# An attention step's input transpose and projections two steps ahead, with a new order of the shared PSUM banks

**Trace summary.** The page is one execution under the profiler, slowest core; times in us unless marked ns, Lnnn a source line. Parts: engine busy times, 40 slices in busy tenths (PEclk is TensorE's granted clock), DMA queues, the critical chain, the costliest instruction groups (busy, mean ns, idle before and its releaser), DMA issues.

```text
span 727.5 us, 13930 instructions
## 1 busy us (share of the span) xinstructions
PE 641.5 (88%) x4196; PEld 475.5 (65%) x4196; DVE 544.3 (75%) x1852; ACT 508.4 (70%) x1415; POOL 312.6 (43%) x326
## 2 busy tenths in 40 slices
PE   5886898788998999887889999999878889999996
PEld 5452775566766777665766676767656666767774
DVE  2869358979878778678877877867787887787764
ACT  1512566787687787776678678788578777868863
POOL 2476056635634515435653451532553465154100
PEclk9989689999999999999999999999999999999999
DMA  8700300998992400600000000000000000000000
GB/s 209 188 1 0 117 1 0 233 121 175 201 126 69 180 2 0 232 2 1 1 1 1 1 1 2 1 1 1 1 2 4 5 1 5 6 0 5 5 2 7
DMA packets 26903, 34.81 MB, mean 48 GB/s; under 512 B 4800, under 2 KB 15424, under 8 KB 26832
## 3 DMA queue, kind: packets, MB, share of 16 engines
q1 hardware_dynamic: 21552, 25.01, 10.8%
q10 hardware_dynamic: 5280, 8.93, 9.6%
HBM read 25.03 MB, written 8.91 MB: 47 GB/s over the span
## 4 chain that ended last, share of the span: by engine, by line
PE 50%; ACT 20%; DVE 15%; issue 13%; DMA 1%; POOL 0%; ACTq 0%; DVEq 0%; SPq 0%; POOLq 0%
PE bank L1095 41%; PE bank L1267 7%; ACT probs L627 6%; ACT q_ones L609 4%; ACT q_stack L610 4%; DVE probs L929 3%; ACT probs_t L641 2%; DVE o_t L966 1%; ACT q_n L600 1%; PE bank L1307 1%; DVE k_split L887 1%; ACT o_t L618 1%; DVE values L880 1%; DMA x_res<-in_x 1%; DVE sumsq L872 1%
## 5 line engine op out<-in xcount | busy, mean ns | idle before, releaser
L929 DVE CUSTOM_DVE_ANT_0 probs<-bank,bias,neg_null 128x128 f32<-128x128 f32 (+3 forms) x384 | 203.1, 548 | 101.4 <-PE bank L1095 96.2
L627 ACT ACTIVATE probs<-probs,neg_max 128x128 f32<-128x128 f32 (+3 forms) x384 | 216.6, 570 | 63.0 <-DVE neg_max L929 61.6
L641 ACT COPY probs_t<-bank 128x512 f32<-128x512 f32 (+2 forms) x216 | 111.7, 519 | 69.4 <-PE bank L1267 69.0
L1095 PE MATMUL bank<-keys,q_stack 128*128 128x128 f32 (+3 forms) x384 | 156.9, 420 | 0.0
L1267 PE MATMUL bank<-ident,probs 128*128 128x128 f32 x960 | 153.9, 275 | 2.9 <-ACT probs_t L641 2.6
L1095 PE MATMUL bank<-probs_t,values 128*64 128x256 f32 x960 | 125.9, 391 | 12.4 <-DVE o_t L966 10.0
L1267 PEld LDWEIGHTS bank<-ident,probs 128*128 128x128 f32 x960 | 116.7, 141 | 21.5 <-issue 4.5
L1095 PE MATMUL bank<-keys,q_ones 128*128 128x128 f32 (+3 forms) x384 | 121.0, 326 | 0.0
L492 POOL COPY r_b<-r_denom 128x512 f32<-128x512 f32 x48 | 29.4, 612 | 193.2 <-DVE null_w L958 193.2
L472 POOL TENSOR_TENSOR r_norm<-sumsq,norm_power 128x9 f32<-128x9 f32 (+1 forms) x48 | 82.9, 1727 | 62.0 <-DVE sumsq L873 61.1
L1095 PEld LDWEIGHTS bank<-probs_t,values 128*64 128x64 f32 x960 | 61.4, 137 | 50.0 <-issue 20.9
(11 more groups left out here) (146 smaller groups left out, 963.2 us busy)
## 6 DMA issues: line engine op xcount, KB each, us to landing
rel_bias<-m_bias ACTq DMA_DIRECT2D x2, 4096.0 KB, 46.5
bias<-rel_bias SPq DMA_DIRECT2D x2, 4096.0 KB, 14.6
bias<-in_attn_bias SPq DMA_DIRECT2D x1, 4096.0 KB, 32.3
bias<-in_attn_bias SPq DMA_DIRECT2D x1, 3072.0 KB, 27.9
bias<-in_attn_bias SPq DMA_DIRECT2D x1, 2048.0 KB, 9.6
w_q<-in_w_q SPq DMA_DIRECT2D x1, 1536.0 KB, 7.4
bias<-in_attn_bias SPq DMA_DIRECT2D x1, 1024.0 KB, 10.0
x_res<-in_x SPq DMA_DIRECT2D x2, 256.0 KB, 5.3
```

Of the source, the lines that this page charges most:

```text
L627: act.activation(probs[:, i % RING, cols], probs[:, i % RING, cols], ACT.Exp, bias=neg_max[:, s % BATCH, h:h + 1], scale=-1.0, accum_out=s ...
L641: act.copy(probs_t[:, i % T_RING, 0:n * w], probs_t_bank[i % 2][:, 0:n * w]).then_inc(copied_scalar, 1)
L929: dve.tensor_tensor_reduce(probs[:, i % RING, cols], scores_ps[i % 2][:, cols], part[:, h, :], -1.0, neg_null[:, s % BATCH, h:h + 1], ALU. ...
L1095: return pe.matmul(to, stationary, moving, start=start, stop=stop, skip_group_check=True)
```

**Old kernel.**

| | before |
|---|---|
| median of 3 runs | 728.53 us (727.65 to 729.74) |
| the profiled execution's own time | 729.32 us |
| its span in the profile | 727.5 us |
| TensorE matmuls busy | 641.5 us (88%) |
| VectorE busy | 544.3 us (75%) |
| ScalarE busy | 508.4 us (70%) |
| GpSimd busy | 312.6 us (43%) |
| chain that ended last | PE 50%, ACT 20%, DVE 15%, issue 13%, DMA 1% |

**Reference program.**

```python
def attention(x, mask, g, Wq, Wkv, null_kv, bias, null_bias, Wout, g_out):
    xn = ln(x, g)
    q = (xn @ Wq).reshape(b, n, 16, 64).transpose(0, 2, 1, 3)
    k, v = split(xn @ Wkv)                       # 64 columns each, shared by the heads
    k, v = concat([null_kv[0], k]), concat([null_kv[1], v])
    q, k = l2norm(q) * q_scale, l2norm(k) * k_scale      # second and third layer only
    sim = einsum("bhid,bjd->bhij", q, k) * scale + concat([null_bias, bias])
    sim = where(causal | ~mask, -big, sim)
    out = einsum("bhij,bjd->bhid", softmax(sim), v).transpose(0, 2, 1, 3).reshape(b, n, 1024)
    return ln(out @ Wout, g_out)

x = x + experts(x)
for l in range(3):
    x = x + attention(x, ...)                    # float32 throughout
```

**Modification.** The step's tables are rewritten. The input transpose, the three projections and the copies behind them (`input_t`, `project_kvn`, `project_q`, `raw_queries`, `keys_values`) go to heads 13 to 15 and now serve step s+2 instead of s+1; the statistics and the norm of the input serve step s+3. The query sums of squares stand at heads 0 and 1, the query transposes at heads 7, 9, 11 and 12 instead of 12 to 15. The widened reciprocals move to heads 2 and 6, the normalization to 4 and 8, the keys to 7 and 8, and the null weights' transpose and the output projection both to head 9. The waits that guard `misc[0]` and `misc[1]` follow the new order. GpSimd takes the first norms ahead of the spreading of the reciprocals. The second block's projections are made before the loop. Wide and narrow steps get the same tables.

```diff
--- before.py
+++ after.py
@@ -73,16 +73,18 @@
 
 
 
-TENSOR_AT_WIDE = dict(input_t=1, project_kvn=2, project_q=(3, 5), r_wide=(5, 7), null_weights_t=8,
-                      project_output=10, keys_t=10, queries_t=(13, 14, 15, 15))
-TENSOR_AT_NARROW = dict(input_t=0, project_kvn=2, project_q=(2, 4), r_wide=(6, 7), null_weights_t=8,
-                        project_output=10, keys_t=8, queries_t=(12, 13, 14, 15))
-SCALAR_AT_WIDE = dict(input_t=0, raw_queries=(3, 5), r_wide=(5, 7), queries_t=(13, 13, 15, 15))
-SCALAR_AT_NARROW = dict(input_t=0, raw_queries=(3, 5), r_wide=(6, 7), queries_t=(12, 13, 14, 15))
-VECTOR_AT_WIDE = dict(keys_values=2, normalize=(6, 8), query_squares=(4, 6), split_keys=10, null_weights_t=9, keys_t=10,
-                      output_stats=11, input_stats=12, null_scores=14, add_output=15, input_norm=13)
-VECTOR_AT_NARROW = dict(keys_values=3, normalize=(7, 8), query_squares=(4, 6), split_keys=7, null_weights_t=8, keys_t=10,
-                        output_stats=12, input_stats=13, null_scores=14, add_output=15, input_norm=14)
+TENSOR_AT_WIDE = dict(null_outputs=2, r_wide=(2, 6), keys_t=7, queries_t=(7, 9, 11, 12), null_weights_t=9,
+                      project_output=9, input_t=13, project_kvn=14, project_q=(14, 15))
+TENSOR_AT_NARROW = dict(null_outputs=2, r_wide=(2, 6), keys_t=7, queries_t=(7, 9, 11, 12), null_weights_t=9,
+                        project_output=9, input_t=13, project_kvn=14, project_q=(14, 15))
+SCALAR_AT_WIDE = dict(r_wide=(2, 6), queries_t=(7, 9, 11, 12), input_t=13, raw_queries=(15, 15))
+SCALAR_AT_NARROW = dict(r_wide=(2, 6), queries_t=(7, 9, 11, 12), input_t=13, raw_queries=(15, 15))
+VECTOR_AT_WIDE = dict(null_outputs=4, query_squares=(0, 1), normalize=(4, 8), split_keys=5, keys_t=8,
+                      null_weights_t=9, null_scores=10, output_stats=11, input_stats=12, add_output=13,
+                      input_norm=14, keys_values=15)
+VECTOR_AT_NARROW = dict(null_outputs=4, query_squares=(0, 1), normalize=(4, 8), split_keys=5, keys_t=8,
+                        null_weights_t=9, null_scores=10, output_stats=11, input_stats=12, add_output=13,
+                        input_norm=14, keys_values=15)
 
 
 def at(h, where):
...
@@ -462,14 +468,16 @@
                 pool.wait_ge(y_var_ready, n.count(1, 1))
                 pool.tensor_tensor(y_rstd[:], y_var[:], rsqrt_power[:, 0:1], ALU.pow).then_inc(y_rstd_ready, 1)
 
-            def queries(m, half):
+            def norms(m, half):
 
                 a, b = (0, 1 + HALF) if half == 0 else (1 + HALF, 1 + HEADS)
-                h0, h1 = half * HALF, (half + 1) * HALF
-
                 pool.wait_ge(sumsq_ready, m.count(2, half + 1))
                 power = pick(norm_power, m.of_layer())[:, a:b]
                 pool.tensor_tensor(r_norm[:, a:b], sumsq[:, a:b], power, ALU.pow).then_inc(norm_ready, 1)
+
+            def queries(m, half):
+
+                h0, h1 = half * HALF, (half + 1) * HALF
                 pool.wait_ge(norm_ready, m.count(2, half + 1))
                 pool.tensor_tensor(q_n[:, h0:h1, :], q_raw[:, h0:h1, :],
                                    r_norm[:, 1 + h0:1 + h1].unsqueeze(2).to_broadcast([P, HALF, DH]),
@@ -501,23 +509,28 @@
                                    ).then_inc(bias_ready, 1)
 
             def step(layer, s):
-                m, after = Step(layer, s + 1), Step(layer, s + 2)
+                m, after = Step(layer, s + 1), Step(layer, s + 3)
+                if m.exists():
+                    norms(m, 0)
                 if s >= 1:
                     spread_reciprocals(Step(layer, s - 1), 1)
                 if m.exists():
-                    for half in range(2):
-                        queries(m, half)
+                    queries(m, 0)
+                    norms(m, 1)
+                    queries(m, 1)
                 if s >= 1:
                     output_rstd(Step(layer, s - 1))
                 if after.exists():
                     input_rstd(after)
+                spread_reciprocals(Step(layer, s), 0)
                 if layer == 0 and s % 2 == 1 and s // 2 + 1 < ROWS:
                     causal(s // 2 + 1)
-                spread_reciprocals(Step(layer, s), 0)
 
             input_rstd(Step(None, 1))
             for half in range(2):
+                norms(Step(None, 0), half)
                 queries(Step(None, 0), half)
+            input_rstd(Step(0, 2))
             masked = pool.to_reg(-BIG)
             causal(0)
             for s in range(BEFORE_LOOP):
@@ -653,10 +666,13 @@
             leaky_slope(CHUNKS + 4)
             for g in range(GROUPS):
                 queries_t(first, g)
+            input_t(Step(0, 1))
+            for half in range(2):
+                raw_queries(Step(0, 1), half)
 
             def step(layer, s):
                 places = SCALAR_AT_WIDE if lot(lots_of(s)[0])[1] == 1 else SCALAR_AT_NARROW
-                m, before = Step(layer, s + 1), Step(layer, s - 1)
+                m, following, before = Step(layer, s + 1), Step(layer, s + 2), Step(layer, s - 1)
                 for i, k, h in heads_of(s):
                     if k == lot(i)[0]:
                         for j in due(i, T_LAG):
@@ -668,14 +684,14 @@
                     if layer * STEPS + s >= 1:
                         for half in at(h, places["r_wide"]):
                             reciprocals_wide(before, half)
-                    if not m.exists():
-                        continue
-                    if h == places["input_t"]:
-                        input_t(m)
-                    for half in at(h, places["raw_queries"]):
-                        raw_queries(m, half)
-                    for g in at(h, places["queries_t"]):
-                        queries_t(m, g)
+                    if m.exists():
+                        for g in at(h, places["queries_t"]):
+                            queries_t(m, g)
+                    if following.exists():
+                        if h == places["input_t"]:
+                            input_t(following)
+                        for half in at(h, places["raw_queries"]):
+                            raw_queries(following, half)
 
             def spread_relative(l):
 
...
@@ -900,7 +916,7 @@
                 t = m.c % STEPS // BATCH
                 dve.wait_ge(k_t_ps, m.count(1, 1))
                 if m.c >= STEPS:
-                    dve.wait_ge(scores_ready, m.count(HEADS, -HEADS))
+                    dve.wait_ge(scores_ready, m.count_before(HEADS))
                 b, cols = m.c % BATCH, slice(P * t, P * (t + 1))
                 link(dve.tensor_copy(keys[:, b, :, cols],
                                      misc[1][:, 0:2 * P].rearrange("p (i c) -> p i c", i=2)))
@@ -1017,16 +1033,20 @@
             times_weights(PAIRS)
             times_weights(PAIRS + 1)
             input_norm(Step(None, 1))
+            input_stats(Step(0, 2))
             keys_t(first)
             for j in range(PAIRS + 2, 2 * PAIRS):
                 times_weights(j)
             null_scores(first)
             for s in range(STEPS // 2, STEPS):
                 add_experts(s)
+            keys_values(Step(0, 1))
+            input_norm(Step(0, 2))
 
             def step(layer, s):
                 places = VECTOR_AT_WIDE if lot(lots_of(s)[0])[1] == 1 else VECTOR_AT_NARROW
-                m, after, before = Step(layer, s + 1), Step(layer, s + 2), Step(layer, s - 1)
+                m, following, after = Step(layer, s + 1), Step(layer, s + 2), Step(layer, s + 3)
+                before = Step(layer, s - 1)
                 for i, k, h in heads_of(s):
                     if k == lot(i)[0]:
                         logits(layer, i)
...
@@ -1199,11 +1219,13 @@
             def input_t(m):
                 pe.wait_ge(xn_ready, m.count(1, 1))
                 if m.layer is not None:
-                    pe.wait_ge(q_ready, m.count(GROUPS, 0))
+                    pe.wait_ge(q_ready, m.count(GROUPS, -1))
                 pe.transpose(misc[0][:, 0:P], xn[:], ident[:]).then_inc(xn_t_ps, 1)
 
             def project_kvn(m):
                 pe.wait_ge(xn_t_sb, m.count(1, 1))
+                if m.layer is not None:
+                    pe.wait_ge(q_ready, m.count(GROUPS, 0))
                 mm(misc[1][:, 0:PROJ], xn_t[:], pick(w_kvn, m.of_layer())).then_inc(kvn_ps, 1)
 
             def project_q(m, half):
@@ -1227,16 +1249,18 @@
 
             def queries_t(m, g, before):
                 pe.wait_ge(q_low, m.count(2, g // 2 + 1))
-                if g >= 2:
+                if g == 1:
+                    pe.wait_ge(keys_ready, m.count(1, 1))
+                elif g == 3 or g == 2 and before is None:
                     pe.wait_ge(q_ready, m.count(GROUPS, g - 1))
-                elif g == 1:
-                    pe.wait_ge(keys_ready, m.count(1, 1))
+                elif g == 2:
+                    pe.wait_ge(y_sb_ready, before.count(1, 1))
                 elif before is None:
                     pe.wait_ge(q_sq_sb, m.count(2, 1))
```

(50 more changed lines are left out.)

**After the run.** Change in run time: +26.6%.

The changed kernel took 922.34 us (median of 4 runs, 920.55 to 926.08) against 729.13 us for the kernel before in the same session: a ratio of 1.266, with a 95% interval of 1.2605 to 1.2707. It is slower by 193 us. The profiled execution took 921.22 us, with a span of 919.4 us.

A forecast was written before the change was run, and what follows sets the result against it. In-order TensorE was taken to set the pace, waiting only some 50 us in the attention loop. From 728.5 us, 24.7 us of waits removed and 9.7 and 1.5 us added gave 715.0 us, 703 to 730 us in 8 cases of 10.

The forecast's parts named there:

- the first transpose of a step: Input transpose, first in a step: its 7.4 us wait for ScalarE to empty the last query bank goes.
- the product with the values: Its 8.9 us wait for the previous step's normalization goes, as that moves from head 6 or 7 to head 4.
- half of the query transposes' 9.6 us: Query transposes, spread over heads 7 to 12, should save half of their 9.6 us of waits, 4.8 us.
- VectorE's copy of the null weights: At head 9, between null weights' transpose and output projection: 15.2 us of waits in place of 5.5 us, 9.7 us more.
- the third group: Query group at head 11 needs the output copied away; with GpSimd's low halves it may cost another 1.5 us.
- the low halves of the queries: GpSimd's low halves at head 7 of the narrowest steps; with the query group at head 11, another 1.5 us.
- The wait of the projection for the scaled copy of the input: Kv projection at head 14, still close behind the scaled copy: half of its 7.2 us wait counted as removed.
- The rival for a slower kernel: VectorE lags; TensorE waits 1.8 us at heads 9 to 11 in 23 steps: about 739.7 us; slower by over 0.3%: 0.18.

**Why the prediction was wrong.**

**The measured cause.** The change put the users of two shared PSUM banks, `misc[0]` and `misc[1]`, so close together in TensorE's fixed order that TensorE stood at them for much longer, and the waits also lowered its clock. The kernel went from 729 to 922 us, where 715 us had been predicted. Of the 191.9 us between the two profiled spans, 94.6 us are more idle time on TensorE and 97.3 us are the same 4196 matmuls at a lower clock (mean granted clock 0.970 before, 0.854 after). Two handovers carry most of it. One is ScalarE's copy of the widened reciprocals (the reciprocals of the softmax sums, spread over the columns of their heads) out of `misc[1]`: with it moved from head 6 to head 5 the kernel took 858.6 us. The other is VectorE's copy of the projected output out of `misc[0]`: with it moved from head 11 to head 9 the kernel took 838.5 us. With both it took 775.3 us. Two table numbers give back 147 of the 193 us.

**What was right.** The prediction said that the first transpose of a step would no longer wait for the last query bank (7.4 us), nor the product with the values for the normalization (8.9 us), and that half of the query transposes' 9.6 us would go. All three waits are gone from the list of the changed kernel, 25.9 us.

**A term that came out near, in part by luck.** For VectorE's copy of the null weights, between their transpose and the output projection at head 9, the prediction put 15.2 us, and 13.4 us were measured. It had worked this out from 1.56 us of VectorE work, and left out the copy of the keys ahead of their mask row, 0.40 us in the trace of the kernel before. And the wait depended on the stop before it: with the reciprocals copied a head earlier, when TensorE stood for less time at head 7, it was 23.1 us.

**The missing term.** The sum has no term for the keys' transpose at head 7 behind the widened reciprocals at head 6. Both use `misc[1]`, and ScalarE must empty it in between. The prediction doesn't say where that copy stands in ScalarE's list. It stands behind the exponentials of its own lot (one or two heads), which wait for VectorE's logits, and these stand behind VectorE's split of the keys. TensorE waited 67.0 us at this place, 22 times, up to 4.2 us each: more than all its waits in the attention loop before (some 50 us).

**A term mis-sized.** The queries go through the two banks in four groups of heads, and the third group, at head 11, waits for the output to be copied away. The prediction gave this and the low halves of the queries, which GpSimd makes, 1.5 us together. The first alone measured 43.3 us, 22 times. The output projection ends at head 9, but VectorE's list had the copy at head 11, behind the logits of that lot: nothing in the data asked for that, and moving the copy to head 9 removed the whole wait. The wait of the projection for the scaled copy of the input was put at 3.6 us left of 7.2 us, and measured 9.6 us in the attention loop, with 8.2 us more for the kv copy, which the sum didn't have.

**The second missing term.** The sum priced waits at their own length and took the full clock of the kernel before for granted, although its page has two slices with a lower clock (6 and 8 tenths) shortly before the loop. The trace of the changed kernel shows the price: two transposes of probabilities took 0.41 us ahead of a wait of 4.11 us and 0.65 us after it, and the granted clock fell from 1.00 to 0.50. The test was to put useless matmuls into the two large waits. With 66 of them, 68.0 us of added work, the kernel was not slower but 83 us faster than the changed one (839.3 us), its granted clock rose from 0.854 to 0.964, and TensorE's time on its own work fell back to 644.1 us, against 641.5 us before. So the clock is a consequence of the waits, and in the changed kernel it doubles their price. The factor isn't fixed: in the five kernels with moved handovers TensorE's matmuls took between 0.5 us (16.8 us for 31.0, both copies moved) and 1.1 us (67.3 us for 62.0, the reciprocals' copy moved alone) longer for each us of idle time above that of the kernel before. The Trainium skill, TensorE: Matmul & The Clock Gate, HAM oscillation, describes the same pattern for waits on transfers: the array falls to the half rate in the wait and starts the next piece of work slow. The trace agrees for this wait of 4.11 us, which is one for a PSUM bank and not for a transfer.

**The rival for a slower kernel.** It had one of the two places, heads 9 to 11: 1.8 us in each of 23 steps, 41.4 us in all, for 739.7 us. The waits measured there were 13.4 us for the null weights and 43.3 us for the output, 56.7 us together. It knew neither of the 67.0 us at head 7 nor of the clock.

**What stays open.** With both copies moved the kernel is still 44 us over the one before: 31.0 us of idle time and 16.8 us of clock by the spans. Four waits stand there: for the split keys (27.3 us), the null weights (23.3 us), the transposed input (20.6 us) and the kv copy (10.1 us), 81.3 us together against some 22 us in the kernel before. Two attempts to move some of them made it slower. With the split and the null weights a head earlier the kernel took 789.3 us, with the keys' transpose a head later 794.7 us. In both the wait at head 7 turned out to have a floor in the steps of 128 keys: GpSimd needs 5.9 us from the first norm to the low halves of the queries, the split of the keys ends with it, and TensorE is at head 7 before that; the kernel before asked for the queries at heads 12 or 13. The last two of the four waits belong to the projections at the end of the step, and no run moved those. Whether the second block of lookahead costs something of its own was not separated from this.

**What to carry to other kernels.**

When an in-order engine hands a buffer to another one and needs it back, look at what stands ahead of the copy in the other engine's list, not only at when its data is ready: moving one copy out from behind the exponentials of its lot gave back 64 us, about 3 us a step. Put the copy that frees a shared bank directly behind the work that fills it. Putting other work between two users of a bank is no sure remedy: with a lot's scores put between the reciprocals and the keys' transpose TensorE waited for GpSimd instead, and the kernel was 19 us slower. Where TensorE is the limit, price a new wait once as idle time and once more for the clock behind it (here 0.5 to 1.1 times the idle time), and test the second part by filling the wait with matmuls that nobody reads.

**What the runs showed of the hardware.**

The granted clock also fell where no wait was as long as 4 us. In the kernel with both copies moved, the longest wait for a handover in the loop is 2.4 us, and still the matmuls behind such a wait lost the full rate: the products with the values of a 128-key step took 0.65 us for four ahead of it and 1.02 us behind it, and 16 matmuls of the output projection took 3.75 us at 347.80 and 2.02 us at 377.65 in the next step. The granted clock was 1.00 through the wait and up to 345.4 us, 1.4 us behind its end, 0.50 from 346.4 to 351.5, and again 1.00 from 377.6 to 379.7.

```profile
339.68 0.65 PE L1115 MATMUL bank<-probs_t,values 128*64 128x256 f32 x4 [0.78 <-issue]
...
343.97 0.44 PE L1115 MATMUL bank<-ident_r,k_split 128*128 128x128 f32 x2 [2.37 <-DVE k_split L904]
...
345.48 1.02 PE L1115 MATMUL bank<-probs_t,values 128*64 128x256 f32 x4
...
347.80 3.75 PE L1115 MATMUL bank<-w_o,o_t 128*128 128x128 f32 x16 [0.99 <-DVE null_wt L986]
...
377.65 2.02 PE L1115 MATMUL bank<-w_o,o_t 128*128 128x128 f32 x16 [0.55 <-DVE null_wt L986]
```

Which of the shorter waits bring the clock down isn't shown. In the kernel with the added matmuls a step of 128 keys had 1.55 us of wait left at head 7, and its clock fell too, to 0.59 from 380 to 400 us.

Some of VectorE's small operations with both inputs in SBUF stretch beside GpSimd's. The 128x64 subtraction took 1.31 us and ended with GpSimd's operation of 1.26 us, where it took 0.22 us without it; the scaling of the keys took 1.12 us beside an operation of 1.05 us, and 0.27 us in the changed kernel. By the Trainium skill, SBUF — State Buffer, SBUF: two separate sides, the two engines share a pair of ports as an exclusive lock: of a VectorE operation with two SBUF inputs and a GpSimd operation that reads SBUF, the one that comes second waits for the whole instruction of the other. These rows agree: VectorE's subtraction started 0.03 us after GpSimd's operation and ended 0.08 us after it. Another row doesn't: the subtraction of 0.22 us, at 326.25 in the changed kernel, ran wholly within an operation of GpSimd that reads SBUF too, a norm of 128x8 elements from 325.66 on, 1.65 us long. So not every operation of GpSimd holds VectorE up, and here the measurement decides.

```profile
325.66 1.65 POOL L476 TENSOR_TENSOR r_norm<-sumsq,norm_power 128x8 f32<-128x8 f32 x1
...
326.25 0.22 DVE L904 TENSOR_TENSOR k_split<-k_n,k_split 128x64 fp32r<-128x64 f32 x1
```
